# Routing of a mixture-of-experts layer as four parts of four tiles instead of 4, 4 and 8

### What does this kernel compute?

```python
def router(x, gate_w, e_bias):              # N_EXPERTS 32, N_GROUP 8, TOPK_GROUP 4, TOP_K 6
    scores = jax.nn.sigmoid(x @ gate_w.T)
    sc = scores + e_bias[None, :]
    group_scores = jax.lax.top_k(sc.reshape(T, 8, 4), 2)[0].sum(-1)
    group_idx = jax.lax.top_k(group_scores, 4)[1]
    masked = jnp.where(<expert is in one of these groups>, sc, 0.0)
    topk_idx = jax.lax.top_k(masked, 6)[1]
    topk_w = jnp.take_along_axis(scores, topk_idx, axis=1)
    return topk_idx, topk_w / (topk_w.sum(-1, keepdims=True) + 1e-20) * 2.5
...
h = relu(x @ up_w[e].T) ** 2 * combine[:, e]    # 32 experts of 64
y = sum over e of h @ down_w[e].T + relu(x @ shared_up_w.T) ** 2 @ shared_down_w.T
```

### What does the change do?

The eight-tile part is replaced by two four-tile parts, so there are four parts of the same code and shape. The third part is called in the steps 16 to 18 and the units that run there, the fourth from unit 14 on. Scores and biased scores have two sets of buffers of their own, the bias is added by VectorE instead of GpSimd (one hand-over less between them), the best two of a group of four are found as the largest of six pair sums, and two pairs of instructions in the selection are fused; a part has 17 pieces and 34 counted instructions instead of 19 and 36 (and two that were not counted). In the steps 8 to 15 the pieces stand at other places of the step (four or two behind the values, one behind the sums in odd steps), and the late draining of what is left goes. The shares of the second group are turned in step 17 instead of 16.

```diff
@@ -41,7 +41,7 @@
 WEIGHTS = 2 * NC // 4
-N_ROUTER = 36
+N_ROUTER = 34
 def shape_constants():
@@ -194,35 +194,33 @@
         r_more = sb("r_more", [P, 10 * n_g + 8 * TPG + 3 * n_e // 2])
-        u_room, wo_room = (a[:, :, :].rearrange("p j d -> p (j d)") for a in (u_sb[:, NT // 2:, :], wo_sb))
-        v_room, v_rest = (v[:, :, :].rearrange("p h d -> p (h d)") for v in v_sl)
-        class Routing:
-            def __init__(self, nt, val, grp, eight, one, c3):
-                self.nt, self.val_ap, self.grp_ap, self.one_ap = nt, val, grp, one
-                self.eight = eight.rearrange("p (t n) -> p t n", n=8)
-                self.c3 = c3.bitcast(BF16).rearrange("p (t k e) -> p t k e", t=nt, k=3)
-            def val(self, i, n=E):
-                return self.val_ap[i][:, 0:self.nt * n].rearrange("p (t e) -> p t e", e=n)
-            def grp(self, i):
-                return self.grp_ap[i].rearrange("p (t g) -> p t g", g=G)
-            def one(self, i, n=None):
-                ap = self.one_ap[:, i, :]
-                return ap.unsqueeze(2).broadcast_to([P, self.nt, n]) if n else ap
-        four = Routing(TPG, [u_room[:, i * n_e:(i + 1) * n_e] for i in range(8)],
-                       [r_more[:, i * n_g:(i + 1) * n_g] for i in range(10)],
-                       r_more[:, 10 * n_g:10 * n_g + 8 * TPG], r_1_sb[:, :, :], r_more[:, 10 * n_g + 8 * TPG:])
-        eight = Routing(2 * TPG, [a[:, i * 2 * n_e:(i + 1) * 2 * n_e] for a in (u_room, wo_room) for i in range(4)],
-                        [v_room[:, i * 2 * n_g:(i + 1) * 2 * n_g] for i in range(10)], v_rest[:, 0:16 * TPG],
-                        v_rest[:, 16 * TPG:24 * TPG].rearrange("p (i t) -> p i t", i=4), v_room[:, 20 * n_g:20 * n_g + 3 * n_e])
-        routings, first_tile = (four, four, eight), (0, TPG, 2 * TPG)
+        u_room = u_sb[:, NT // 2:, :].rearrange("p j d -> p (j d)")
+        vals = [u_room[:, i * n_e:(i + 1) * n_e] for i in range(8)]
+        grps = [r_more[:, i * n_g:(i + 1) * n_g] for i in range(10)]
+        eights = r_more[:, 10 * n_g:10 * n_g + 8 * TPG].rearrange("p (t n) -> p t n", n=8)
+        pair_sums = u_room[:, 2 * n_e:2 * n_e + 6 * n_g].rearrange("p (g k) -> p g k", k=6)
+        parts3 = [ap.bitcast(BF16).rearrange("p (t k e) -> p t k e", t=TPG, k=3)
+                  for ap in (r_more[:, 10 * n_g + 8 * TPG:], v_sl[0][:, :, :].rearrange("p h d -> p (h d)")[:, 0:3 * n_e // 2])]
+        score_sl = [sb(f"score{s}", [P, n_e]) for s in range(2)]
+        biased_sl = [sb(f"biased{s}", [P, n_e]) for s in range(2)]
+        def val(i):
+            return by_expert(vals[i])
+        def by_expert(ap):
+            return ap.rearrange("p (t e) -> p t e", e=E)
+        def grp(i):
+            return grps[i].rearrange("p (t g) -> p t g", g=G)
+        def one(i, n=None):
+            ap = r_1_sb[:, i, :]
+            return ap.unsqueeze(2).broadcast_to([P, TPG, n]) if n else ap
         one_col = sb("one_col", [P, 1])
@@ -300,7 +298,7 @@
         def routed_at(n):
-            return {7: 0, 11: 1}.get(n)
+            return {7: 0, 11: 1, 15: 2}.get(n)
         def units_of(unit, n, half):
@@ -316,7 +314,7 @@
         DOWN, FIN = 6, 7
-        MARKS_LATE, LOGITS_LATE, ROUTE_LATE = (0, 9), (0, 12), (0, 13)
+        LOGITS_LATE, ROUTE_LATE = (0, 12), (0, 13)
         ROUTING_LATE = range(14, NC + 17)
@@ -437,11 +435,9 @@
             def scores(k):
-                w = routings[k]
+                score = by_expert(score_sl[k % 2][:, :])
                 pool.wait_ge(act_sig, k + 1)
-                tt(w.val(2), w.val(2), one_col[:, 0:1].unsqueeze(2).broadcast_to([P, w.nt, E]), ALU.add).then_inc(pool_plus1, 1)
-                pool.wait_ge(dve_score, k + 1)
-                tt(w.val(1), w.val(0), over(eb_b[:, :], [P, w.nt, E], 1), ALU.add).then_inc(pool_biased, 1)
+                tt(score, score, one_col[:, 0:1].unsqueeze(2).broadcast_to([P, TPG, E]), ALU.add).then_inc(pool_plus1, 1)
             def weights_rest(k):
@@ -449,14 +445,12 @@
                 tt(weight(n, count, 1), nat[:, n:n + count, :].rearrange("p c m -> p (c m)"), f32(weight(n, count, 0)), ALU.subtract).then_inc(pool_wlo, 1)
-            def marks(w, k):
-                if k:
-                    pool.wait_ge(act_x2t, 2 * NT)
-                nc.gpsimd.memset(w.val_ap[7], 1.0).then_inc(pool_marks, 1)
-                nc.gpsimd.memset(w.grp_ap[9], 1.0).then_inc(pool_marks, 1)
-                pool.wait_ge(pool_marks, 4 * k + 2)
-                for mark in (w.val(7), w.grp(9)):
+            def marks():
+                nc.gpsimd.memset(vals[7], 1.0).then_inc(pool_marks, 1)
+                nc.gpsimd.memset(grps[9], 1.0).then_inc(pool_marks, 1)
+                pool.wait_ge(pool_marks, 2)
+                for mark in (val(7), grp(9)):
                     nc.gpsimd.memset(mark[:, :, 0:1], 0.0).then_inc(pool_marks, 1)
@@ -465,10 +459,8 @@
                 tt(in_lo[c % 3], inner_sl[c % IN_SLOTS], f32(in_hi[c % IN_SLOTS]), ALU.subtract).then_inc(pool_inlo, 1)
-                if (g, c) == MARKS_LATE:
-                    marks(eight, 1)
                 if (g, c) == ROUTE_LATE:
-                    scores(2)
+                    scores(3)
                 if c == LAG + 5 and g:
@@ -479,7 +471,7 @@
                 t, t1, t3 = (Tile(q, s, lag) for lag in (0, 1, 3))
-                if q * ATT_SLOTS + s in (8, 12):
+                if q * ATT_SLOTS + s in (8, 12, 16):
                     scores(q - 2)
@@ -577,11 +569,10 @@
             def route(k):
-                w = routings[k]
                 act.wait_ge(pe_lg, k + 1)
-                if k:
-                    act.wait_ge(dve_r, k * N_ROUTER)
-                activation(w.val_ap[2], bank(7)[:, 4 * P - w.nt * E:4 * P], ACT.Exp, scale=-1.0).then_inc(act_sig, 1)
+                if k > 1:
+                    act.wait_ge(dve_r, (k - 1) * N_ROUTER)
+                activation(score_sl[k % 2][:, :], bank(7)[:, 3 * P:4 * P], ACT.Exp, scale=-1.0).then_inc(act_sig, 1)
             once = Count()
@@ -643,8 +634,8 @@
                     activation(gate_t[:, :], bank(6)[:, 2 * P:2 * P + E], ACT.Copy).then_inc(act_gate, 1)
-                if n in (13, 16):
-                    shares(n // TPG - 3 if n == 16 else 0)
+                if n in (13, 17):
+                    shares(n // TPG - 3)
                 if t.live and s % 2 == 0:
@@ -823,87 +814,81 @@
                 free(ins)
                 dve.wait_ge(dve_r, routed.n)
-            def best_cut(w, n_best, src, n, gt, tie):
-                for j in range(w.nt):
-                    last = nc.vector.max(w.eight[:, j, :], src[:, j, :])
+            def best_cut(n_best, src, n, gt, tie):
+                for j in range(TPG):
+                    last = nc.vector.max(eights[:, j, :], src[:, j, :])
                 then(last)
                 yield
-                cut = w.eight[:, :, n_best - 1].unsqueeze(2).broadcast_to([P, w.nt, n])
+                cut = eights[:, :, n_best - 1].unsqueeze(2).broadcast_to([P, TPG, n])
                 free(tt(tie, src, cut, ALU.is_equal))
                 then(tt(gt, src, cut, ALU.is_gt))
                 yield
-            def best(w, n_best, n, keep, gt, tie, pre, mark):
-                free(red(w.one(0), gt, AX.X, ALU.add))
+            def best(n_best, n, keep, gt, tie, pre, mark):
+                free(red(one(0), gt, AX.X, ALU.add))
                 flat = lambda ap: ap.rearrange("p t n -> p (t n)")
                 then(nc.vector.tensor_tensor_scan(flat(pre), flat(mark), flat(tie), 0.0, ALU.mult, ALU.add))
                 yield
-                then(ts(w.one(1), w.one(0), -1.0, float(n_best), ALU.mult, ALU.add))
-                then(tt(pre, pre, w.one(1, n), ALU.is_le))
+                then(stt(pre, pre, float(-n_best), one(0, n), ALU.add, ALU.add))
+                then(stt(tie, pre, 0.0, tie, ALU.is_le, ALU.mult))
                 yield
-                then(tt(tie, tie, pre, ALU.mult))
                 then(tt(keep, gt, tie, ALU.add))
+            def router(k):
+                score, biased = (by_expert(sl[k % 2][:, :]) for sl in (score_sl, biased_sl))
+                c3 = parts3[k // 3]
+                dve.wait_ge(pool_plus1, k + 1)
+                then(nc.vector.reciprocal(score, score))
                 yield
-            def router(k):
-                w = routings[k]
-                val, grp, one = w.val, w.grp, w.one
-                dve.wait_ge(pool_plus1, k + 1)
-                nc.vector.reciprocal(w.val_ap[0], w.val_ap[2]).then_inc(dve_score, 1)
+                then(tt(biased, score, over(eb_b[:, :], [P, TPG, E], 1), ALU.add))
+                quad = biased_sl[k % 2][:, :].rearrange("p (g a) -> p g a", a=EPG)
+                free(tt(pair_sums[:, :, 0:2], quad[:, :, 0::2], quad[:, :, 1::2], ALU.add))
+                free(tt(pair_sums[:, :, 2:4], quad[:, :, 0:2], quad[:, :, 2:4], ALU.add))
                 yield
-                dve.wait_ge(pool_biased, k + 1)
```

(96 more changed lines are left out.)

### What does the profiler show before the change?

The page is one execution under the profiler, slowest core; times in us unless marked ns, Lnnn a source line. Parts: engine busy times, 40 slices in busy tenths (PEclk is TensorE's granted clock), DMA queues, the critical chain, the costliest instruction groups (busy, mean ns, idle before and its releaser), DMA issues.

```text
span 399.6 us, 9114 instructions
## 1 busy us (share of the span) xinstructions
PE 345.0 (86%) x3621; PEld 275.6 (69%) x3621; DVE 299.3 (75%) x646; ACT 207.1 (52%) x390; POOL 224.9 (56%) x247
## 2 busy tenths in 40 slices
PE   0498888999999898997989959998779879999991
PEld 0225577999999798896988958676446456777760
DVE  3978795776666878878788774774998968888951
ACT  3344273444645265243452547665466666786661
POOL 0457374545647166262542636595547657897891
PEclk9999998999999999999999989999698989999997
DMA  3980040000000000000000000000000000010010
GB/s 77 352 217 15 0 121 2 15 2 17 2 2 16 0 16 2 2 3 0 4 2 2 2 2 2 2 0 0 3 0 0 1 28 1 0 28 0 0 30 27
DMA packets 11853, 9.92 MB, mean 25 GB/s; under 512 B 1401, under 2 KB 10402, under 8 KB 11810
## 3 DMA queue, kind: packets, MB, share of 16 engines
q1 hardware_dynamic: 11810, 9.33, 8.2%
HBM read 8.28 MB, written 1.05 MB: 23 GB/s over the span
## 4 chain that ended last, share of the span: by engine, by line
PE 55%; DVE 23%; POOL 7%; ACT 7%; issue 5%; DMA 1%; SPq 1%; DVEq 0%; ACTq 0%; POOLq 0%
PE psum L1074 7%; PE psum L1075 6%; PE psum L1076 6%; PE psum L1338 6%; PE psum L1297 5%; PE psum L1348 3%; PE psum L1187 3%; PE psum L1188 3%; PE psum L1189 3%; DVE cst L991 3%; PE psum L1305 3%; PE psum L1211 2%; POOL att_a L509 2%; PE psum L1093 2%; DVE cst L1052 2%
## 5 line engine op out<-in xcount | busy, mean ns | idle before, releaser
L467 POOL TENSOR_TENSOR parts<-nat,parts 128x512 fp32r<-128x512 f32 x48 | 62.3, 1308 | 18.9 <-ACT parts L629 15.0
L1074 PE MATMUL psum<-parts 128*128 128x256 f32 (+1 forms) x160 | 53.0, 331 | 11.2 <-DVE att_d L977 7.2
L607 ACT ACTIVATE att_d<-psum 128x512 f32<-128x512 f32 x63 | 37.7, 599 | 28.8 <-PE psum L1076 28.0
L1075 PE MATMUL psum<-parts 128*128 128x256 f32 (+1 forms) x160 | 49.8, 311 | 0.0
L1076 PE MATMUL psum<-parts 128*128 128x256 f32 (+1 forms) x160 | 49.8, 311 | 0.0
L935 DVE TENSOR_TENSOR att_d<-psum,att_d 128x512 f32<-128x512 f32 x55 | 37.9, 689 | 15.1 <-ACT att_d L607 14.9
L492 POOL TENSOR_TENSOR lnst<-lnst,eps 128x1 f32<-128x1 f32 x16 | 3.0, 190 | 73.9 <-DVE lnst L1012 73.9
L1187 PE MATMUL psum<-parts 128*128 128x512 f32 x72 | 40.1, 557 | 4.4 <-DVE att_d L911 2.8
L1074 PEld LDWEIGHTS psum<-parts 128*128 128x128 f32 x160 | 31.6, 198 | 16.5 <-DVE att_d L977 10.2
L509 POOL TENSOR_TENSOR att_a<-att_a,cst 128x1024 f32<-128x1024 f32 x16 | 30.5, 1909 | 21.1 <-DVE cst L1052 21.1
L662 ACT ACTIVATE att_b<-psum 128x1024 f32<-128x1024 f32 x16 | 16.4, 1025 | 47.6 <-PE psum L1305 47.6
(11 more groups left out here) (236 smaller groups left out, 869.8 us busy)
## 6 DMA issues: line engine op xcount, KB each, us to landing
x_sb<-x SPq DMA_DIRECT2D x4, 256.0 KB, 5.7
ctx<-ctx SPq DMA_DIRECT2D x16, 64.0 KB, 1.9
out<-att_d SPq DMA_DIRECT2D x4, 256.0 KB, 2.5
att_a<-L_xattn_Wq SPq DMA_DIRECT2D x1, 512.0 KB
att_a<-L_xattn_Wkv SPq DMA_DIRECT2D x1, 512.0 KB
att_c<-L_xattn_Wkv SPq DMA_DIRECT2D x1, 512.0 KB, 6.6
bv_b<-L_xattn_bkv SPq DMA_DIRECT2D x1, 512.0 KB, 7.3
wo_sb<-L_xattn_Wo SPq DMA_DIRECT2D x1, 512.0 KB, 9.1
```

The lines of the kernel that those rows point to most:

```text
L467: tt(in_lo[c % 3], inner_sl[c % IN_SLOTS], f32(in_hi[c % IN_SLOTS]), ALU.subtract).then_inc(pool_inlo, 1)
L607: activation(relu_sl[c % 3], bank(h_bank(g, c)), ACT.Relu).then_inc(act_relu, 1)
L1074: mm(out, w[0], v[0], start=True, stop=False)
L1075: mm(out, w[1], v[0], start=False, stop=False)
```

### How long did it take before?

| | |
|---|---|
| time, median of 3 runs | 401.85 us (401.3 to 402.36) |
| profiled execution | 401.35 us, span 399.6 us |
| busy: TensorE, VectorE, ScalarE, GpSimd | 345.0, 299.3, 207.1, 224.9 us |
| mean granted TensorE clock | 0.968 |
| chain that ended last | TensorE 55%, VectorE 23%, GpSimd 7%, ScalarE 7%, issue 5% |
| routing instructions on VectorE, summed over their groups: one four-tile part | 14.2 us |
| the same, the eight-tile part | 23.6 us |
| first and last piece of the eight-tile part | about 279 and 323 us |
| TensorE waiting for the end of the second part's routing (222 to 262 us) | 4.1 us, once |
| first VectorE piece of the eight-tile part waiting for GpSimd | 3.3 us, once |

### Did it help?

New time over old: 0.9914, so faster.

The changed kernel takes 398.32 us (398.01 to 398.96), the kernel before 401.77 us beside it: a ratio of 0.9914, 95% interval 0.9898 to 0.9931, so 3.4 us faster. The profiled execution has a span of 397.0 us against 399.6 us.

The account below looks back on a forecast made before the run. The prediction took the eight-tile routing to bound the feed-forward where it runs. Its terms, minus 8, minus 4, plus 3 and minus 1.5, sum to minus 10.5 us, giving 391.5 us, between 386.5 and 397.5 us.

Parts of the forecast that it names:

- The feed-forward, minus 8 us: Feed-forward: 23.6 us of routing leaves, one four-tile part enters; part of the gain capped by TensorE's pace; minus 8 us.
- 14 us for the fourth part: Feed-forward: the one four-tile part put there keeps the 14 us, from 14.2 us in the attention steps.
- a relief of 9 us: Feed-forward: VectorE is relieved of about 9 us by the change of routing there.
- capped by TensorE's pace: Feed-forward: TensorE's pace, 1.61 us a unit when free of routing, caps part of the gain.
- 20 units between the first and the last piece of the eight-tile part: Feed-forward, 279 to 323 us: 20 units need 32 us at the free pace, so about 12 us is lost.
- The second hand-over with GpSimd: Feed-forward: one hand-over between VectorE and GpSimd goes, 1.5 us.
- The attention steps 8 to 15, minus 1.5 us: Steps 8 to 15: better places and two pieces less give minus 1.5 us, TensorE being nearly full there.
- The wait in step 16, minus 4 us: Step 16: TensorE waits 4.1 us for the second part's last pieces; that part ends earlier, minus 4 us.
- The third part in the steps 16 to 18, plus 3 us: Steps 16 to 18: the third part's 12 us enter, VectorE about a third idle but in the chain; plus 3 us.
- the strongest way to a slower kernel: Steps 16 to 18: pieces delay residual and softmax, drain grows nearly 12 us, fourth part stays dear; about 404 us; slower 0.06.

### Why was the forecast too large, point by point?

The main cause of the outcome: the change takes the routing of tiles 8 to 11 (the third part) out of the units 14 to 32 of the feed-forward and puts it into the steps 16 to 18, where the attention ends and the first units run. There it costs 6.1 us: with that part's instructions left out, one small copy in their place and all else kept, the kernel took 392.2 us instead of 398.3 us. The feed-forward gives 7.8 us between unit 9 and unit 36 (a stretch runs here from the first masked scores of tile 15, or from the last VectorE instruction of a unit, to the next such point), the attention steps before give 1.6 us, and what stays is 3.4 us. The forecast was a gain of 10.5 us.

That it is the place which counts shows in a kernel with all of the change but the third part left beside the fourth, from unit 14 on with two pieces to a unit: it took 402.0 us beside 401.8 us of the kernel before, so nothing was won. Against that kernel the changed one is 10.2 us shorter between unit 14 and unit 36 (47.0 against 57.2 us) and 6.6 us longer from tile 15 to unit 9 (43.2 against 36.6 us).

**The feed-forward, minus 8 us: right in size, but in part by luck.** The stretch from unit 9 to unit 36 fell from 63.8 to 56.0 us, by 7.8 us. It grows with VectorE's work: with 18.4, 23.6 and 30.0 us of routing in the units 14 to 36 they took 47.0, 53.9 and 57.2 us (the changed kernel, the one before, and one with both late parts there), though not in proportion. I had taken 14 us for the fourth part and a relief of 9 us, capped by TensorE's pace; it took 18.4 us, the relief was about 5 us (23.6 - 18.4), and nothing was capped: at 1.61 us a unit the 22 units would take 35 us, and they took 47.0 us. I had also counted 20 units between the first and the last piece of the eight-tile part, where there are 19, so that stretch lost 13 us and not 12. That the gain still came to 7.8 us has more than the volume in it: the clock was 0.96 between 280 and 300 us instead of 0.80, so a stretch of 6.8 us at half speed at 282 us is gone. The wait in front of it is not: VectorE waited for GpSimd before the first piece in both kernels, the kernel before and the changed one:

```profile
DVE u_sb L856 <- POOL u_sb L442: 3.3, 1, 3.3
```

```profile
DVE score L845 <- POOL score L440: 3.1, 1, 3.1
```

The second hand-over with GpSimd, which I had priced at 1.5 us, is gone; VectorE had waited 0.3 us for it. Put back for the fourth part, it cost 1.9 us in the units 12 to 16, but the whole kernel took 398.3 us with it and the clock did not fall there, so it is not the main part. What ended the stretch at half speed is not shown; the shorter first instructions of a four-tile part (0.95 instead of 1.75 us for the first reciprocal) are the likely reason.

**The attention steps 8 to 15, minus 1.5 us: right.** The first masked scores of tile 15 came 1.6 us earlier. A part cost 11.9 and 11.6 us there instead of 13.9 and 14.5 us: before, two instructions of each part took 1.8 to 1.9 us, and none takes over 1.2 us now. I had counted two pieces less; there is one less, 18 instead of 19. How much the places gave and how much the fewer instructions, no run separates.

**The wait in step 16, minus 4 us: wrong, it was worth nothing.** TensorE had waited 4.1 us for the last routing piece of the second part. The wait is gone, since the part ends at 224.7 instead of 233.9 us. But with the third part left out, which leaves this effect and a few small pieces of work that were moved (the turning of the second group's shares, the third part's logits and exponential), the stretch from tile 15 to unit 9 took 36.7 us, against 36.4 us before. TensorE then waits in the same step for VectorE's values instead. Its waits between 226 and 250 us, the kernel before and the one without the third part:

```profile
PE psum L1159 <- DVE r_more L895: 4.1, 1, 4.1
```

```profile
PE psum L1063 <- DVE v L975: 2.8, 1, 2.8
PE psum L1139 <- DVE cst L991: 0.5, 1, 0.5
```

The last tiles go through a chain of softmax, transposes, output and residual that has its own length. And the clock fell all the same, for 6.8 us at 237 us instead of 3.4 us at 234 us. So step 16 did get 2.1 us shorter, from one tile's x2 (the layer norm's result behind the attention) to the next, but step 17, in which TensorE now ran at half clock for 6 us, got 2.0 us longer: its 64 matmuls of the attention shares with the values took 2.9 instead of 1.9 us. The stretch 240 to 250 us (length, busy us and count of TensorE, weight loads, VectorE, ScalarE and GpSimd, then clock, DMA share, GB/s), the kernel before and the one without the third part:

```profile
240.00:250.00 10.00, 10.00 (x162) 8.46 (x162) 5.04 (x12) 7.88 (x16) 6.32 (x8) 1.00 0.01 2
```

```profile
240.00:250.00 10.00, 10.00 (x112) 8.22 (x110) 3.96 (x8) 6.57 (x16) 3.48 (x6) 0.81 0.01 2
```

I read a wait, and the low clock behind it, as a cost without asking which wait would end next and what the clock would do behind that one.

**The third part in the steps 16 to 18, plus 3 us: wrong, it was 6.1 us.** I took VectorE's idle third in that stage as room. It is idle there because it waits in the chain, so pieces ahead of the residual of the last tile move the end of the attention, and TensorE, busy 7.0 of the 10 us from 250 to 260 us, waits: the changed kernel then had 6.8 us at half clock from 260.8 us on, which the kernel without the third part did not have. Counted from tile 15, the last tile's x2 came 4.7 us later than in the kernel without the third part, and unit 9 6.5 us later, so 1.8 us came behind x2, where the half clock lies. No other place that I tried was cheaper. With the pieces behind x2 instead of ahead of the residual the kernel took 402.1 us, with them in the units only 400.1 us, with all of them ended by unit 13 399.2 us, and with all of them from unit 14 on 402.0 us. In the first three the same 40 instructions took 15.5, 16.7 and 17.0 us instead of 11.9 us. The forecast had named, as the strongest way to a slower kernel, an end of the attention that grows by nearly all of the third part; the runs show that mechanism at half that size.

The two wrong steps took 4 us (forecast as a gain, worth nothing) and 3 us (6.1 instead of 3), and 10.5 less 7 is about the 3.4 us that was measured. The sum closes this well because the first term came out near its size for other reasons than the ones given.

**The placing beside GpSimd.** In the steps 8 to 15 fewer of a part's instructions run beside one of GpSimd, 12 and 10 of 40 instead of 16 and 15 of 43, and the traces bear out that this counts. In the changed kernel the greater-than comparison on 32 elements a partition took 0.18 us at its fastest, and 1.33 us in the feed-forward, where GpSimd runs its 1.3 us subtractions. 15 of its 160 routing instructions took over 0.3 us more than the shortest of their kind, and all 15 ran while GpSimd had an instruction running, which holds for only 55 of the 160. Reductions of 128 elements stayed between 0.27 and 0.29 us in all parts, and the large product with one operand in PSUM stayed within 0.68 and 0.70 us. Copies that convert to bf16 were drawn out too: with one input in SBUF they took mostly 0.23 us, and 1.2 us at most. The Trainium skill says the same in SBUF — State Buffer, section Who interferes with whom: a VectorE instruction with two SBUF inputs contends with a GpSimd instruction that reads SBUF, one with at most one SBUF input outside the two-port modes does not, and where they contend the one issued first holds the shared ports for its whole length. By that rule a part's price depends on its surroundings, and the traces agree: 11.6 to 11.9 us in the attention, 18.4 us in the feed-forward.

What stays open: how the 6.1 us divide between the delayed chain and the clock, beyond what is said above; why the clock was low for 6.8 us and not for 3.4 us when the old wait was gone; and how the 7.8 us of the feed-forward divide between volume, the first instructions' shorter size and the clock.

### What carries over to other kernels?

A stage in which an engine is idle a third of the time has room only if that engine waits for something that is late anyway; where it is a link of the chain, as at the end of a pipeline, work put there costs much of its length: here 6.1 us for 11.9 us of VectorE work. Before counting a wait as won, look for the wait that would end next, and at the clock behind it: here a wait of 4.1 us gave nothing. When work is moved between stages, price it in both: the routing of four tiles was worth 10.2 us out of the feed-forward's units and cost 6.6 us at the end of the attention, between two kernels that differ only in where the late pieces stand.

### What did the runs show that I had not expected?

The same 40 VectorE instructions took from 11.6 to 18.6 us by their place alone, and the drawn-out ones all stood beside GpSimd's work. The lengthening goes by instruction and not by size: the greater-than comparison on 32 elements grew by 1.15 us, the one on 128 elements by about 1.1 us (0.28 us at its fastest with the third part in the units alone, 1.36 us in the changed kernel), both near the length of one GpSimd subtraction. It fits this that one part of eight tiles in 51 instructions, at 23.6 us, was cheaper in the feed-forward than two parts of four tiles with 80 instructions, at 30.0 us, though each part alone has fewer; no run shows that this is the only reason.
